# Late work of a two-layer decoder: order of the late chains, the second cross-attention's scale and sum on GpSimd, one projection and the feed-forward rows moved

## What was changed

Seven things are moved. (1) E's product with `ln_gamma` and the sum into x go from VectorE to GpSimd, for both batch rows. (2) The late chain of batch row 1 has gaps: its first nine steps stay at pairs 2 to 18, the next six come at pairs 22 to 32 where they came at 20 to 30, `M_gates` comes after pair 36 (after pair 32 before) and `M_b2` after pair 38 (after 34). (3) The first output turn of batch row 0 comes after pair 30 (28 before). (4) D's last projection comes inside M's first pair, behind two hidden chunks. (5) In F the steps of batch row 1's norm come about a chunk later, and D's norm of row 0 ahead of `F_split 1 1`. (6) F's bias rows are added by GpSimd in an item of their own. (7) VectorE's sum of a D head comes earlier in the one head without side work.

```diff
-    12: [("split", "F", 0), ("F_gate", 0)], 14: [("F_split", 0, 0)], 15: [("F_split", 0, 1)]}
+    12: [("split", "F", 0), ("F_gate", 0)], 14: [("F_split", 0, 0)], 15: [("F_split", 0, 1), ("F_bias", 0)]}
 F_ITEMS = [
-    ("x_add", "X", 1), ("stats", "F", 1), ("chunk", 3), ("hat", "F", 1), ("chunk", 4), ("turnx", "F", 1),
-    ("chunk", 5), ("split", "F", 1), ("F_gate", 1), *chunks(6, 10), ("F_split", 1, 0), ("chunk", 10),
-    ("F_split", 1, 1), ("chunk", 11), ("F_out", 0), ("chunk", 12), ("stats", "D", 0), ("chunk", 13), ("hat", "D", 0),
-    ("chunk", 14), ("turnx", "D", 0), ("chunk", 15), ("split", "D", 0), ("chunk", 16), ("keys", "D", 0),
+    ("x_add", "X", 1), ("stats", "F", 1), ("chunk", 3), ("hat", "F", 1), ("chunk", 4), ("chunk", 5),
+    ("turnx", "F", 1), ("chunk", 6), ("split", "F", 1), ("F_gate", 1), *chunks(7, 10), ("F_split", 1, 0),
+    *chunks(10, 12), ("F_out", 0), ("stats", "D", 0), *chunks(12, 14), ("hat", "D", 0), ("F_split", 1, 1),
+    ("chunk", 14), ("turnx", "D", 0), ("chunk", 15), ("F_bias", 1), ("split", "D", 0), ("chunk", 16), ("keys", "D", 0),
 M_PAIRS = range(2, B * NE * NM, 2)
-M_LATE = {2 * i: items for i, items in enumerate(late_chain(1), 1)}
-Y_OUT = {NE * NM * (b + 1) - 4: [("y_out", b, 0)] for b in range(B)} | {NE * NM: [("y_out", 0, 1)]}
+M_AT = [2, 4, 6, 8, 10, 12, 14, 16, 18, 22, 24, 26, 28, 30, 32, 36, 38]
+M_LATE = dict(zip(M_AT, late_chain(1)))
+Y_OUT = {NE * NM - 2: [("y_out", 0, 0)], NE * NM: [("y_out", 0, 1)], B * NE * NM - 4: [("y_out", 1, 0)]}
...
# GpSimd
                 if b:
                     pool.wait_ge(y_mm, NM * (2 + k))
+                    if k:
+                        pool.wait_ge(ln_hat, ln_index("D", 0) + 1)
                 split_hi(F_W1e[b][k][:], k)
                 split_lo(F_W1e[b][k][:], k, 1 + 2 * b + k)
-                if k:
-                    pool.wait_ge(f_bias_s, 2 * b + 2)
-                    add_row(b, f_bias[:, b], "F")
+
+            def f_add_bias(b):
+                pool.wait_ge(f_bias_s, 2 * b + 2)
+                add_row(b, f_bias[:, b], "F")
...
+            def e_ln_piece(b):
+
+                pool.wait_ge(e_norm, 5 * b + 5)
+                g.tensor_tensor(e_og[:], e_on[:], row("ln_gamma").unsqueeze(1).to_broadcast((P, NT, P)),
+                                ALU.mult).then_inc(e_scaled, 1)
+                pool.wait_ge(e_scaled, b + 1)
+                pool.wait_ge(x_written[b], W_E_BETA)
+                g.tensor_tensor(x[b][:], e_og[:], x[b][:], ALU.add).then_inc(x_written[b], 1)
...
# VectorE, e_ln_piece
                 last.then_inc(e_norm, 1)
-                dve.wait_ge(e_norm, 6 * b + 5)
-                v.tensor_tensor(e_og[:], e_on[:], row("ln_gamma").unsqueeze(1).to_broadcast((P, NT, P)),
-                                ALU.mult).then_inc(e_norm, 1)
-                dve.wait_ge(e_norm, 6 * b + 6)
-                dve.wait_ge(x_written[b], W_E_BETA)
-                v.tensor_tensor(x[b][:], e_og[:], x[b][:], ALU.add).then_inc(x_written[b], 1)
...
# VectorE, loop over D's heads
                     max_scores(gh + 1, 0)
+                if gh % H and not start:
+                    d_add(gh - 1)
                 follow(do, start)
...
-                if gh % H:
+                if gh % H and start:
                     d_add(gh - 1)
...
# TensorE
-            project(2 * HEADS - 1)
+
             def m_pair(n):
 
                 for m in range(n + 2, min(n + 4, M_CHUNKS)):
                     m_hidden(m)
+                if n == 2:
+                    project(2 * HEADS - 1)
                 m_output(n)
                 m_output(n + 1)
```

More of the change, by code:

```diff
@@ L330, in build @@
         m_raw2 = [sem(f"m_raw2{i}") for i in range(2)]
+        e_scaled = sem("e_scaled")
         w2_hi_s, w2_ready = sem("w2_hi"), sem("w2_ready")
@@ L615, in x_bias @@
                 g.tensor_copy(causal_bf[:], const("causal", P)).then_inc(bf_ready, 1)
-            do = {"stats": norm, "F_main": f_main, "F_gate": f_gate, "F_split": f_split, "X_bias": x_bias,
-                  "E_o": e_o_piece, "E_s": e_beta}
+            do = {"stats": norm, "F_main": f_main, "F_gate": f_gate, "F_split": f_split, "F_bias": f_add_bias, "X_bias": x_bias,
+                  "E_o": e_o_piece, "E_s": e_beta, "E_ln": e_ln_piece}
             norm("A", 0)
@@ L1030, in e_s_piece @@
                                 e_lim[:, b * NT * C:(b + 1) * NT * C], ALU.min).then_inc(e_norm, 1)
-                dve.wait_ge(e_norm, 6 * b + 1)
+                dve.wait_ge(e_norm, 5 * b + 1)
                 v.tensor_reduce(e_nmax[:, b], e_s[:], AX, ALU.max, negate=True).then_inc(e_max, 1)
@@ L1037, in e_o_piece @@
                 v.reciprocal(e_rsum[:, b], e_sum[:, b]).then_inc(e_norm, 1)
-                dve.wait_ge(e_norm, 6 * b + 2)
+                dve.wait_ge(e_norm, 5 * b + 2)
                 v.tensor_tensor(e_rsum2[:, b], e_rsum[:, b], e_rsum[:, b], ALU.mult).then_inc(e_norm, 1)
@@ L1043, in e_o_piece @@
                 last.then_inc(e_norm, 1)
-                dve.wait_ge(e_norm, 6 * b + 4)
+                dve.wait_ge(e_norm, 5 * b + 4)
                 for i in range(NT):
```

## The program it belongs to

```python
x = x + A(ln(x))        # L0 attention, 16 heads
x = x + X(ctx, ln(x))   # L0 cross-attention, 8 heads
x = x + F(ln(x))        # L0 experts: one main MLP, 2 of 8 experts picked per batch row
x = x + D(ln(x))        # L1 attention, 8 heads, causal
x = x + E(ln(x), ctx)   # L1 cross-attention, 1 head, 77 context tokens
x = x + M(ln(x))        # L1 experts, dense: all 8 run, 2 of 8 weigh in per token

def E(q, ctx):
    context = softmax(mask(q @ Wq.T ... @ K.T)) @ V
    return (context - mu) * rsqrt(var + eps) * ln_gamma + ln_beta

def M(x):
    lang_probs = softmax(x @ lang_w.T + lang_b)
    router_probs = softmax(x @ router_w.T + router_b + 0.1 * (lp[idx] + lp[idx + 1]))
    top_p, top_i = top_k(router_probs, 2);  top_p = top_p / top_p.sum(-1)
    h = gelu(einsum('bsd,edh->bseh', x, w1) + b1)
    expert_out = einsum('bseh,ehd->bsed', h, w2) + b2
    return (top_p[..., None] * take(expert_out, top_i)).sum(2)
```

## Baseline

| | before |
|---|---|
| median of 3 runs | 511.65 us (511.14 to 514.78) |
| the profiled execution: its time | 514.58 us |
| its span in the profile | 512.8 us |
| TensorE busy | 482.2 us (94%) |
| VectorE busy | 376.7 us (73%) |
| ScalarE busy | 301.1 us (59%) |
| GpSimd busy | 195.4 us (38%) |
| chain that ended last, by engine | PE 72%, DVE 16%, ACT 4%, issue 4%, POOL 2% |

### Its profile

How to read it: one execution, slowest core, us unless ns; L and a number is a source line. 1 busy time by engine, 2 the same in 40 slices (tenths; PEclk the granted TensorE clock), 3 DMA queues, 4 the chain that set the end, 5 groups by cost and what they waited for, 6 DMA issues and landing times.

```text
span 512.8 us, 8627 instructions
## 1 busy us (share of the span) xinstructions
PE 482.2 (94%) x2852; PEld 398.6 (78%) x2852; DVE 376.7 (73%) x929; ACT 301.1 (59%) x631; POOL 195.4 (38%) x254
## 2 busy tenths in 40 slices
PE   3999999999999999998899999999999998799996
PEld 2888888989888889787787787787767787576884
DVE  5477878786788787733636877686798797898996
ACT  1356666755666666645346655656455578477673
POOL 4134333333534336511432656557564022310221
PEclk9999999999999999999899999999999999799999
DMA  8900000000000030003001110110000211004100
GB/s 222 313 16 1 2 1 1 1 2 1 1 0 2 2 91 3 0 2 91 4 1 42 42 43 24 39 42 22 24 18 1 85 46 37 0 2 121 46 21 20
DMA packets 23104, 18.37 MB, mean 36 GB/s; under 512 B 3299, under 2 KB 18949, under 8 KB 23061
## 3 DMA queue, kind: packets, MB, share of 16 engines
q1 hardware_dynamic: 23061, 17.83, 12.2%
HBM read 17.27 MB, written 0.56 MB: 35 GB/s over the span
## 4 chain that ended last, share of the span: by engine, by line
PE 72%; DVE 16%; ACT 4%; issue 4%; POOL 2%; DMA 1%; SPq 1%; ACTq 0%; DVEq 0%; POOLq 0%
PE psum L1450 61%; PE psum L1635 6%; DVE pT_lo L1193 3%; PE psum L1681 3%; DVE neg_max L1170 2%; ACT pT_hi L848 1%; PE psum L1461 1%; DVE xhat L954 1%; DVE bn L943 1%; DVE h_lo L1366 1%; SPq L393 1%; ACT probs L839 1%; DVE x L1138 1%; POOL rstd L489 1%; DMA x<-x_dram 1%
## 5 line engine op out<-in xcount | busy, mean ns | idle before, releaser
L839 ACT ACTIVATE probs<-psum,neg_max 128x592 f32<-128x592 f32 (+4 forms) x128 | 82.2, 642 | 85.6 <-DVE neg_max L1170 85.4
L1170 DVE TENSOR_REDUCE neg_max<-psum 128x1 f32<-128x592 f32 (+4 forms) x128 | 80.0, 627 | 36.5 <-PE psum L1450 35.5
L533 POOL TENSOR_SCALAR probs<-probs,rdenom 128x589 f32<-128x589 f32 x64 | 48.7, 762 | 93.6 <-DVE rdenom L1187 93.6
L1450 PE MATMUL psum<-k_hi,q_hi 128*128 128x296 f32 (+1 forms) x192 | 70.3, 366 | 2.5 <-ACT probs L839 2.2
L1193 DVE TENSOR_TENSOR pT_lo<-psum,pT_hi 128x512 fp32r<-128x512 f32 (+1 forms) x80 | 53.1, 681 | 25.8 <-ACT pT_hi L848 25.5
L728 ACT ACTIVATE h_full<-psum,M_b 128x512 f32<-128x512 f32 x64 | 43.6, 688 | 28.3 <-PE psum L1450 16.5
L1450 PE MATMUL psum<-k_hi,q_lo 128*128 128x296 f32 (+1 forms) x192 | 58.9, 307 | 0.0
L1450 PE MATMUL psum<-k_lo,q_hi 128*128 128x296 f32 (+1 forms) x192 | 58.7, 306 | 0.0
L1450 PE MATMUL psum<-z_hi,w_hi 128*128 128x512 f32 x120 | 55.1, 460 | 2.1 <-ACT h_full L728 2.0
L848 ACT CAST pT_hi<-psum 128x512 fp32r<-128x512 f32 (+1 forms) x80 | 45.1, 585 | 9.5 <-PE psum L1635 9.5
L1366 DVE TENSOR_TENSOR h_lo<-h_full,h_hi 128x512 fp32r<-128x512 f32 x64 | 48.2, 777 | 3.1 <-PE psum L1450 1.9
(11 more groups left out here) (257 smaller groups left out, 1110.9 us busy)
## 6 DMA issues: line engine op xcount, KB each, us to landing
M_w<-M_w_dram SPq DMA_DIRECT2D x16, 256.0 KB, 2.7
g_bc<-g_rows SPq DMA_DIRECT2D x16, 256.0 KB, 3.4
F_W1e<-F_W1e_dram SPq DMA_DIRECT2D x4, 256.0 KB, 2.9
F_W2e<-F_W2e_dram SPq DMA_DIRECT2D x4, 256.0 KB, 3.2
x<-x_dram SPq DMA_DIRECT2D x2, 256.0 KB, 3.0
X_WqT<-X_WqT_dram SPq DMA_DIRECT2D x1, 512.0 KB, 7.3
X_WkT<-X_WkvT_dram SPq DMA_DIRECT2D x1, 512.0 KB, 9.0
X_WvT<-X_WkvT_dram SPq DMA_DIRECT2D x1, 512.0 KB, 5.4
```

The lines of the kernel that those rows point to most:

```text
L533: g.tensor_scalar(probs[hd.p][:, i, 0:S + C], probs[hd.p][:, i, 0:S + C], rdenom[:, hd.p, i:i + 1], 1.0, ALU.mult, ALU.mult).then_inc(prob ...
L839: a.activation(dst, src, ACT.Exp, bias=neg_max[:, hd.p, i:i + 1], accum_out=sums[:, hd.p, i:i + 1]).then_inc(exp_done, 1)
L1170: v.tensor_reduce(neg_max[:, hd.p, i:i + 1], scores, axes, ALU.max, negate=True).then_inc(max_ready, 1)
L1450: return nc.tensor.matmul(out, lhsT, rhs, start=start, stop=stop, skip_group_check=True)
```

## A guess before measuring

TensorE was taken to bound the kernel, with time won or lost only in its idle stretches and the lower clock after them. Gains of 10.6 us less losses of 9 us gave net -1.6 us: 510.0 us, range 505.0 to 515.0.

## On the chip

The edit cost 1.6% of the run time.

The changed kernel took 520.79 us (median of 4 runs, 518.97 to 521.42) against 511.7 us before: a ratio of 1.0159, interval 1.0111 to 1.0207. It is slower by 1.6%. The execution of the kernel before that was profiled took 514.58 us, 2.9 us more than its median, so every lead and every loss of clock read against its trace is larger than against the median by up to that much.

What follows compares the result with a forecast made beforehand.

Steps and rivals of the forecast that it cites:

- The gates' price: In M, row 1's late gates: a new TensorE wait of 5.6 us and about 3.4 us of lower clock, 9 us lost.
- The relief of VectorE at E's end: At E's end in row 1: two VectorE passes go, giving about 1.4 us of wait and 3.4 us of clock.
- The clock gains: Behind E's and F's waits: shorter waits give back 3.4 us and perhaps 1.5 us of lower clock.
- The two waits of 0.88 and 1.23 us: TensorE's waits for the sum (0.88 us) and for the gates (1.23 us) go, a gain of 2.1 us.
- F, D and the projection: F's xhat wait shrinks by about 1.2 us, perhaps 1.5 of clock; less VectorE work in D and projection, about 1.
- route to the other side: E's and F's remaining waits still lower the clock, 4.9 us of gains are lost, and the kernel takes 515 us.

## Afterwards

### Why the prediction was wrong

The prediction was 510.0 us (505.0 to 515.0); the kernel took 520.79 us. The main cause of the slowdown is the place of the gates of batch row 1: VectorE asks for their load at the start of pair 36, with the halves of chunks 38 and 39 (the high and low parts of their hidden values, which TensorE needs next) behind that wait, and the gates are turned only after pair 36. TensorE waited 5.07 us there and ran 9.5 us at half clock behind it. With only this move (and that of the bias step behind it) in the kernel before, the time rose from 512.04 to 522.69 us. With the halves put ahead of the wait, and the gates just as late, the changed kernel fell from 520.79 to 513.9 us; with row 1's late chain, its steps between the pairs, in its old places, to 511.05 us.

- **The gates' price was seen, and put too low.** The forecast was a wait of 5.6 us and 3.4 us of clock, 9 us, less a wait of 1.23 us that would go: 7.8 us net. Measured alone it is 10.7 us. The wait is 5.0 us; the half clock behind it lasts 9.3 us and costs 4.7, not 3.4 as taken from the shorter wait at E's end. And the 1.23 us did not go: with the gates alone late TensorE stood 1.84 us for unit 7's product instead (the last outputs of row 0 times their gate row), which VectorE makes after the same router steps.
- **The relief of VectorE at E's end failed as a step, and is the largest miss.** It was to give 1.4 us of wait and 3.4 us of clock, since two passes of 0.69 us leave VectorE. It gave nothing. TensorE's waits there went from 2.83 to 2.97 us: the one wait that the forecast looked at fell from 2.37 to 1.47 us, and two for the low halves, 0.95 and 0.55 us, stood where one of 0.46 us had been. The granted clock still fell to 0.50, for about 6.8 us in both kernels, which costs 3.4 us in both. While GpSimd ran the two passes, VectorE's cast to the high half took 0.94 us for 0.42 and the two low halves 3.3 us for 2.25. With row 1's chain in its old places the kernel took 508.65 us with the passes on VectorE and 511.05 us with them on GpSimd; at a like mean clock the two are 0.4 us apart. The forecast took the passes off one engine and did not ask what they do to it from the other.
- **The clock gains were taken from an execution that had more to give back than the median.** The forecast took 3.4 + 1.5 = 4.9 us of clock loss, read from the profiled execution, off the median of 511.65 us. That execution took 514.58 us at a mean clock of 0.990, which is 5.1 us lost in its 512.8 us. Of 25 later runs of the same kernel 18 had 0.995 or more; at 0.996 and 510.3 us only 2.0 us are lost in the whole kernel. So even if both slow stretches had gone, the median run could gain some 2 us by it and not 4.9.
- **The two waits of 0.88 and 1.23 us, forecast as 2.1 us gained, were replaced.** The changed kernel has 1.45 us at the first hidden chunk of row 1, whose split moved next to its use, and 2.12 us for unit 7's product, with 1.6 us of lower clock behind it: 5.2 us in place of the 2.1 us that went. (The second overlaps with the gates' price above, as it comes with the late gates alone too, at 1.84 us.) The late places as a whole cost 520.79 - 511.05 = 9.7 us, no more than the gates' place alone in the old kernel; what the other late steps cost or give by themselves was not measured.
- **F, D and the projection were right in kind, and close in size in part by luck.** Forecast was 1.2 us of F's wait, 1.5 of clock and about 1 for D and the projection, 3.7 us. The kernel that keeps these moves and the later output turn, with row 1's chain in its old places and E's passes on VectorE, took 508.65 against 512.04 us, 3.4 us less. Of the terms, TensorE's wait for D's norm fell from 2.54 to 0.99 us in the changed kernel, somewhat more than the 1.2 us of the forecast. An earlier wait of 1.48 us for F's own norm of row 1, which the forecast left out, is gone too, and may make up for clock that the median run could not give back. What D and the projection are worth alone was not measured. The rows, first of the kernel before, then of the changed one (TensorE's waits, and the window of 10 us from 252, whose clock is 0.83 in the one and 1.00 in the other):

```profile
232.28 0.66 PE L1461 MATMUL psum<-consts,xhat 128*128 128x128 f32 x4 [1.48 <-DVE xhat L954]
...
252.00:262.00 10.00, 9.99 (x53) 8.73 (x54) 4.16 (x7) 2.65 (x4) 0.00 (x0) 0.83 0.01 2
```
```profile
248.51 0.66 PE L1471 MATMUL psum<-consts,xhat 128*128 128x128 f32 x4 [0.99 <-DVE xhat L968]
...
252.00:262.00 10.00, 10.00 (x65) 8.68 (x65) 4.07 (x6) 3.67 (x7) 3.40 (x5) 1.00 0.01 2
```

Summed by the runs: gates +10.7, E on GpSimd +2.4, F with the rest -3.4, makes +9.7 us; measured were +9.1 us. The forecast's route to the other side was that the clock stays low behind E's and F's waits, which would give 515 us. Behind E's it did, behind F's it did not. Even with both, that route stops 5.8 us short of the measured 520.79 us, as it leaves the gates' price and E's 1.4 us of wait as they were.

### What to carry to other kernels

When a step of a side chain is put later, look for its consumer in every engine's list, and place it at least the measured latency ahead of it; here the turn came after the very pair in which VectorE asked for the load, 4.2 us after its input was ready, and 6 us of latency became 5 us of wait. If it must be late, put the work that the busiest engine needs ahead of the wait: moving one product behind the halves of two chunks saved 6.9 us. And work moved from VectorE to GpSimd is free only where VectorE's next instructions are not slowed beside it: read their durations next to GpSimd's rows before counting the relief. And take a gain of clock from a run whose mean clock is that of the median run.

### What the runs showed of the hardware

- **The same cast on VectorE took 0.42 us alone and 0.64 to 1.54 us when it began after a GpSimd product or sum of 128x512 had begun.** Which of the two begins first decides. From the timeline of the kernel before, first a cast that began ahead of GpSimd's sum and kept its 0.42 us, then M's steady part, where every `y_sum` meets a high half:

```profile
440.58 0.42 DVE L1357 CAST h_hi<-h_full 128x512 fp32r<-128x512 f32 x1
...
440.75 1.38 POOL L588 TENSOR_TENSOR y_sum<-y_sum,y_part 128x512 f32<-128x512 f32 x1 [3.54 <-DVE y_part L1428]
...
476.71 1.29 POOL L588 TENSOR_TENSOR y_sum<-y_sum,y_part 128x512 f32<-128x512 f32 x1 [20.00 <-DVE y_part L1428]
476.78 1.51 DVE L1357 CAST h_hi<-h_full 128x512 fp32r<-128x512 f32 x1
...
479.55 0.43 DVE L1357 CAST h_hi<-h_full 128x512 fp32r<-128x512 f32 x1
```

  The cast that starts 0.07 us after GpSimd's sum ends 0.29 us after it (478.29 against 478.00), close to GpSimd's 1.29 us and its own 0.43 us in a row. Later starts gave shorter stretches: 0.94 us for a cast 0.43 us behind GpSimd's start, 0.64 us for one 0.93 us behind it. Beside GpSimd's small `rstd` (128x4, 1.01 us) a cast kept 0.42 us. The stretched casts were in the trace before, and would have priced E's move.

- **The length of a wait did not by itself say how long the half clock lasts.** By windows of 1 us in the six traces, the granted clock stayed at 0.50 for about 10.2 us around a wait of 5.07 or 4.98 us. Around E's end it did so for about 6.8 us with 2.83, 2.97, 3.06 and 3.07 us of waits in all, but for only 3.4 us with 3.33 and 3.34 us. It lasted 3.4 us around single waits of 2.10, 2.12, 2.54 and 3.32 us, and did not fall around single waits of 1.34, 1.45, 1.48 and 1.84 us. TensorE was busy through the slow stretches once its wait was over (5.70 of 5.70 us and 9.44 of 9.50 us in the changed kernel). So the price of a wait is best read as a range, from several executions.
